# A two-layer graph network kernel: two transposes taken from TensorE to VectorE blocks and DMA, weights loaded by column thirds

## The edit

- The PE stage `x_T` is gone, and `y_T` is left only for the last three units (v >= 29). In their place VectorE transposes the tile within its 32x32 blocks, four DMAs write the blocks to their places in DRAM, in runs of 32 elements (128 bytes), and one DMA loads the transposed tile into SBUF.
- The low halves of x^T from unit 4 on and of y^T up to unit 28 are computed by GpSimd instead of VectorE.
- Weights are laid out and loaded by column thirds instead of row thirds, so that the products for q and k wait for one third each; there are two staging buffers instead of three.
- All five lists of steps are ordered anew (54 instead of 56 warm steps).

```diff
-WSLOTS, NSTAGE, BANKS = 8, 3, 6
+WSLOTS, NSTAGE, BANKS = 8, 2, 6
+LATE, EARLY = UNITS - 3, 4
...
+        y_low = lambda v: (g_yTl, v + 1) if v < LATE else (d_yTl, v - LATE + 1)
+        x_low = lambda v: (d_xTl, v + 1) if v < EARLY else (g_xTl, v - EARLY + 1)
...
             def load_x_T(v):
 
                 if v >= NXT:
-                    sp.wait_ge(d_xTl, v - (NXS if v >= NTAIL + NXS else NXT) + 1)
-                dma(x_T_tile(v), I["xT"][v]).then_inc(s_xT[v % NXT], 16)
+                    sp.wait_ge(*x_low(v - (NXS if v >= NTAIL + NXS else NXT)))
+                if half(v):
+                    sp.wait_ge(s_xb, 64 * (v - GRAPHS + 1))
+                dma(x_T_tile(v), x_turned[v - GRAPHS] if half(v) else I["xT"][v]).then_inc(s_xT[v % NXT], 16)
+
+            def turn_x(v):
+                sp.wait_ge(d_xb, v + 1)
+                turn(x_turned[v], xb[:, :], s_xb)
+
+            def turn_y(v):
+                sp.wait_ge(d_yb, v + 1)
+                turn(y_turned[v], yb[:, :], s_yb)
+
+            def load_y_T(v):
+                sp.wait_ge(s_yb, 64 * (v + 1))
+                if v > 0:
+                    sp.wait_ge(g_yTl, v)
+                dma(yT[:, :, :], y_turned[v]).then_inc(s_yT, 16)
...
+            def turn(to, blocks, done):
+                for q in range(4):
+                    dma(to.rearrange("(a r) t (q s) -> q r t a s", a=4, q=4)[q],
+                        blocks[32 * q:32 * q + 32, :].rearrange("r (t a s) -> r t a s", t=KT, a=4)).then_inc(done, 16)
...
-            def x_T(v):
-                if v == GRAPHS:
-                    pe.wait_ge(s_ident, 16)
-                pe.wait_ge(s_x[v % NX], 16 * (v // NX + 1))
-                if ("x_T", v) in freed:
-                    pe.wait_ge(*freed["x_T", v])
-                ps = bank["x_T", v]
-                for t in range(KT):
-                    done = tr(ps[:, t * 128:(t + 1) * 128], x[:, v % NX, t * 128:(t + 1) * 128], ident[:, :])
-                done.then_inc(p_xT, 1)
-
             def q_T_01(v):
-                pe.wait_ge(d_xTl, v + 1)
-                if v % GRAPHS < 2:
-                    weights_in(6 * half(v) + 1)
+                pe.wait_ge(*x_low(v))
...
                 for f in range(2):
+                    if v % GRAPHS < 2:
+                        pe.wait_ge(d_wl[f], 6 * half(v) + 1)
                     done = pair_T(ps[:, f * 256:(f + 1) * 256], Wq, v, f)
...
             def y_T_high(v):
-                act.wait_ge(p_yT, v + 1)
...
-                av(yTh[:, v % NYT, :, :], t3(bank["y_T", v]), ACT.Copy).then_inc(a_yTh, 1)
+                if v < LATE:
+                    act.wait_ge(s_yT, 16 * (v + 1))
+                else:
+                    act.wait_ge(p_yT, v - LATE + 1)
+                av(yTh[:, v % NYT, :, :], yT[:, :, :] if v < LATE else t3(bank["y_T", v]), ACT.Copy).then_inc(a_yTh, 1)
...
+            def y_blocks(v):
+                dve.wait_ge(d_y, v + 1)
+                if v > 0:
+                    dve.wait_ge(s_yb, 64 * v)
+                vec.transpose(yb[:, :], y[:, v % NY, :]).then_inc(d_yb, 1)
...
+            def x_blocks(v):
+                dve.wait_ge(d_res, v + 1)
+                if v > 0:
+                    dve.wait_ge(s_xb, 64 * v)
+                vec.transpose(xb[:, :], tail[:, v % NTAIL, :]).then_inc(d_xb, 1)
...
+            def x_T_low(v):
+                pool.wait_ge(a_xTh, v + 1)
+                s = v % NXT
+                g.tensor_tensor(xTl[:, :, s, :], x_T_tile(v), xTh[:, :, s, :], ALU.subtract).then_inc(g_xTl, 1)
+
+            def y_T_low(v):
+                pool.wait_ge(a_yTh, v + 1)
+                g.tensor_tensor(yTl[:, v % NYT, :, :], yT[:, :, :], yTh[:, v % NYT, :, :], ALU.subtract).then_inc(g_yTl, 1)
```

More of the change, by code:

```diff
@@ L30 @@
[L30 to L34, removed]
@@ new lines @@
+logits1@12:5 probs_T1@15 h_proj@13:4 gat_probs_T0@11:3 qk_T_2@17:0 gate_proj@13:4 scores@16 weighted_T@11:3
+context@15:0 src_dst@13:4 gat_probs_T1@12:2 o_back@11:3 gat_probs_T2@12:5 v_proj@17:1 out_proj@15:4 probs_T1@16
+logits0@13:2 logits2@13:1 gat_probs_T0@12:5 probs_T0@16 h_proj@14:0 gate_proj@14:3 scores@17 context@16:5
+weighted_T@12:1 logits1@13:4 gat_probs_T2@13:0 v_proj@18:3 o_back@12:5 src_dst@14:1 gat_probs_T0@13:2 k_T_01@19:0
+q_T_01@19:1 probs_T0@17 logits2@14:3 logits0@14:2 probs_T1@17 out_proj@16:0 qk_T_2@19:4 logits1@14:1 gat_probs_T1@13:5
@@ new lines @@
+gat_probs_T1@18:5 v_proj@23:1 o_back@17:2 out_proj@21:4 weighted_T@18:3 logits2@19:5 logits0@19:1 probs_T1@22
+probs_T0@22 gat_probs_T1@19:0 h_proj@20:2 gate_proj@20:0 scores@23 context@22:4 o_back@18:0 v_proj@24:5 src_dst@20:2
+qk_T_2@25:3 q_T_01@25:2 gat_probs_T2@19:1 logits2@20:5 logits1@20:3 logits0@20:4 probs_T0@23 gat_probs_T0@19:2
+h_proj@21:0 probs_T1@23 k_T_01@25:1 out_proj@22:2 scores@24 src_dst@21:0 weighted_T@19:5 context@23:1
+gat_probs_T2@20:3 gat_probs_T1@20:4 o_back@19:2 v_proj@25:0 gate_proj@21:5 gat_probs_T0@20:3 logits1@21:4 logits0@21:2
@@ new lines @@
+v_proj@28:5 h_proj@24:1 context@26:5 scores@27 gat_probs_T1@23:4 gate_proj@24:1 q_T_01@29:0 gat_probs_T2@23:3
+src_dst@24:5 gat_probs_T0@23:1 o_back@22:2 out_proj@26:4 h_proj@25:5 probs_T0@27 logits0@24:2 logits2@24:0
+logits1@24:3 probs_T1@27 qk_T_2@29:1 k_T_01@29:5 weighted_T@23:0 context@27:1 scores@28 src_dst@25:5 o_back@23:0
+gate_proj@25:4 v_proj@29:3 gat_probs_T2@24:5 logits0@25:4 logits2@25:2 gat_probs_T1@24:1 out_proj@27:0 probs_T1@28
+logits1@25:3 gat_probs_T0@24:1 probs_T0@28 h_proj@26:5 gate_proj@26:1 scores@29 weighted_T@24:4 context@28:1
@@ new lines @@
+logits0@30:2 src_dst@31:3 weighted_T@29:4 warm@31:6 warm@32:6 warm@33:6 warm@34:6 warm@35:6 warm@36:6 warm@37:6
+logits1@31:5 o_back@29:3 gat_probs_T1@30:4 logits0@31:0 logits2@31:1 warm@38:6 warm@39:6 warm@40:6 warm@41:6 warm@42:6
+warm@43:6 gat_probs_T2@30:2 warm@44:6 gat_probs_T0@30:4 gate_proj@31:2 warm@45:6 warm@46:6 weighted_T@30:4
+gat_probs_T0@31:3 gat_probs_T1@31:0 o_back@30:2 warm@47:5 warm@48:5 gat_probs_T2@31:5 warm@49:4 warm@50:4 warm@51:4
+weighted_T@31:5 warm@52:0 warm@53:0 o_back@31:0
@@ new lines @@
+gat_probs_T_out0@2 gat_probs_T_out2@2 y_T_high@4 leaky2@3 gat_probs_T_out1@2 leaky1@3 probs_T_out0@6 leaky0@3
+x_T_high@11 qk_out_2@9 gat_exp2@3 probs_T_out1@6 h_tanh@4 gat_exp4@3 gat_exp5@3 weighted_T_out@2 context_high@6
+gat_exp3@3 gate_tanh@3 att_exp1@7 att_exp0@7 gat_probs_T_out2@3 elu_exp@2 k_out_01@9 gat_exp0@3 gat_exp1@3
+probs_T_out1@7 gat_probs_T_out1@3 leaky2@4 leaky1@4 gat_probs_T_out0@3 y_T_high@5 leaky0@4 gate_tanh@4 gat_exp4@4
+probs_T_out0@7 gat_exp2@4 gat_exp3@4 q_out_01@11 h_tanh@5 gat_exp0@4 gat_exp5@4 weighted_T_out@3 gat_exp1@4
@@ new lines @@
+gat_probs_T_out1@5 x_T_high@14 leaky1@6 gat_probs_T_out0@6 context_high@9 att_exp0@10 weighted_T_out@5 att_exp1@10
+leaky0@7 leaky2@7 elu_exp@5 y_T_high@8 gat_exp2@6 gat_exp3@6 gate_tanh@7 gat_exp4@7 qk_out_2@13 gat_exp5@7 h_tanh@8
+probs_T_out0@10 leaky1@7 probs_T_out1@10 gat_probs_T_out1@6 gat_exp0@7 gat_exp1@7 gat_exp2@7 gat_exp3@7
+weighted_T_out@6 context_high@10 gat_probs_T_out1@7 x_T_high@15 gat_probs_T_out2@7 att_exp0@11 elu_exp@6 leaky2@8
+leaky0@8 att_exp1@11 k_out_01@13 leaky1@8 gat_probs_T_out0@7 gat_exp0@8 y_T_high@9 gat_exp1@8 q_out_01@15
@@ new lines @@
+weighted_T_out@7 gat_exp4@8 gate_tanh@8 probs_T_out1@11 h_tanh@9 gat_exp2@8 probs_T_out0@11 gat_exp3@8 elu_exp@7
+gat_exp5@8 gat_probs_T_out1@8 gat_probs_T_out0@8 context_high@11 att_exp1@12 gat_probs_T_out2@8 y_T_high@10
+att_exp0@12 weighted_T_out@8 leaky1@9 leaky0@9 gate_tanh@9 leaky2@9 h_tanh@10 qk_out_2@15 gat_exp2@9 gat_exp3@9
+gat_exp0@9 gat_exp1@9 weight_high2@8 gat_exp4@9 gat_exp5@9 weight_high0@8 probs_T_out1@12 probs_T_out0@12
+gat_probs_T_out0@9 gat_probs_T_out1@9 weight_high1@8 gat_probs_T_out2@9 elu_exp@8 att_exp1@13 context_high@12
@@ new lines @@
+gat_exp4@11 gat_exp5@11 weight_high0@10 q_out_01@17 att_exp1@15 att_exp0@15 gat_probs_T_out1@11 weight_high2@10
+elu_exp@10 gate_tanh@12 leaky2@12 y_T_high@13 gat_probs_T_out2@11 k_out_01@17 leaky0@12 gat_exp4@12 gat_exp5@12
+h_tanh@13 probs_T_out0@15 leaky1@12 gat_exp0@12 gat_probs_T_out0@11 probs_T_out1@15 qk_out_2@17 gat_exp1@12
+gat_exp2@12 x_T_high@18 gat_exp3@12 weighted_T_out@11 context_high@15 att_exp1@16 att_exp0@16 gat_probs_T_out1@12
+y_T_high@14 elu_exp@11 gat_probs_T_out2@12 gate_tanh@13 probs_T_out1@16 leaky2@13 leaky0@13 weight_high1@10
@@ new lines @@
+gat_exp1@16 k_out_01@21 weighted_T_out@15 gat_exp4@16 gat_exp5@16 context_high@19 att_exp1@20 elu_exp@15
+gat_probs_T_out2@16 att_exp0@20 gat_probs_T_out1@16 gat_probs_T_out0@16 leaky1@17 leaky2@17 y_T_high@18 leaky0@17
+weighted_T_out@16 gate_tanh@16 gat_exp4@17 gat_exp5@17 h_tanh@18 gate_tanh@17 probs_T_out0@20 x_T_high@24
+probs_T_out1@20 gat_exp0@17 gat_exp1@17 context_high@20 gat_exp2@17 x_T_high@25 gat_probs_T_out0@17 gat_exp3@17
+gat_probs_T_out2@17 y_T_high@19 att_exp1@21 leaky0@18 att_exp0@21 elu_exp@16 qk_out_2@23 leaky2@18 h_tanh@19
@@ new lines @@
```

(109 more changed lines are left out.)

616 lines of the change are left out of this document (267 added, 349 removed).

## The program it belongs to

```python
x = layernorm(x + L0(x))          # attention: softmax(mask(q k^T)) v, then @ Wf
x = layernorm(x + L1(x, adj))     # graph attention
x = layernorm(x + L2(x))
x = layernorm(x + L3(x, adj))

def L1(feat_in, adj):
    h = einsum('bnd,ade->bane', feat_in, W)          # 12 heads of 32
    th = tanh(h)
    attn = leaky(th @ w_src + (th @ w_dst)^T)
    attn = softmax(where(~adj, -999.0, attn))
    out = elu(attn @ h + b)
    gate = sigmoid(feat_in @ H_w.T + H_b)
    return gate * out + (1 - gate) * feat_in
```

## Baseline

| | before |
|---|---|
| time, median of 3 runs (lowest to highest) | 537.29 us (537.24 to 537.58) |
| the profiled execution: its time, its span | 537.1 us, 535.2 us |
| spans of the 8 cores | 532.6 to 535.2 us |
| TensorE matmuls busy | 521.1 us, 97% of the span |
| ScalarE busy | 476.2 us, 89% |
| VectorE busy | 465.7 us, 87% |
| GpSimd busy | 298.4 us, 56% |
| TensorE share of the chain that ended last | 86% |
| low half of y^T on VectorE (L1037), 32 times | 17.6 us, 549 ns each |
| low half of x^T on VectorE (L983), from PSUM 16 times, from SBUF 13 times | 545 ns, 627 ns each |
| DMA packets, moved | 19266, 27.06 MB |

### Profiler output for the unedited kernel

One profiled execution on the slowest core, in us unless ns is written; L12 is line 12 of the kernel. 1 busy time (PEld: TensorE's weight loads), 2 busy tenths in 40 slices (PEclk: granted clock), 3 DMA queues, 4 the chain that ended last, 5 costly groups with the idle time before them and its releaser, 6 DMA issues.

```text
span 535.2 us, 15990 instructions; the slowest of 8 cores (532.6 to 535.2 us)
## 1 busy us (share of the span) xinstructions
PE 521.1 (97%) x5160; PEld 483.8 (90%) x5160; DVE 465.7 (87%) x1268; ACT 476.2 (89%) x1765; POOL 298.4 (56%) x482
## 2 busy tenths in 40 slices
PE   8999999999999999999999999999999999999993
PEld 8989989999999999999999999999999999998772
DVE  3576898989989999989999899898989889899986
ACT  4666899998899999999998999998899799999893
POOL 0035637574565576665655655667565528577652
PEclk9999999999999999999999999999999999999997
DMA  7985012220211210102101010001100111000001
GB/s 194 229 255 135 2 33 76 76 61 3 61 47 31 59 33 21 34 29 61 32 31 32 18 31 18 32 32 32 31 18 16 33 32 33 16 19 15 19 32 61
DMA packets 19266, 27.06 MB, mean 51 GB/s; under 512 B 3504, under 2 KB 18736, under 8 KB 19184
## 3 DMA queue, kind: packets, MB, share of 16 engines
q1 hardware_dynamic: 19184, 26.03, 17.4%
HBM read 19.44 MB, written 6.29 MB: 48 GB/s over the span
## 4 chain that ended last, share of the span: by engine, by line
PE 86%; DMA 5%; ACT 5%; issue 1%; DVE 1%; SPq 1%; POOL 1%; POOLq 0%; ACTq 0%; DVEq 0%
PE W L601 12%; PE W L602 12%; PE W L603 12%; PE W L764 7%; PE W L592 5%; PE W L594 5%; PE W L593 5%; PE S L682 5%; PE W L778 4%; PE W L703 4%; PE W L754 4%; PE S L689 4%; DMA xT<-in_xT 3%; ACT L L909 2%; PE W L721 2%; PE W L788 2%
## 5 line engine op out<-in xcount | busy, mean ns | idle before, releaser
L909 ACT ACTIVATE L<-W,mG 128x128 f32<-128x128 f32 x384 | 141.3, 418 | 2.7 <-DVE mG L1089 2.1
L1185 POOL TENSOR_TENSOR pT<-pT,rT 128x384 f32<-128x384 f32 x64 | 53.6, 855 | 99.6 <-DVE rT L1007 99.5
L909 ACT ACTIVATION_READ_ACCUMULATOR L<-W,mG 128x1 f32 x384 | 98.0, 259 | 0.0
L1080 DVE COPY_PREDICATED_SCALAR W<-nota,masked 128x512 f32 x96 | 70.9, 744 | 11.0 <-ACT W L898 10.5
L1201 POOL TENSOR_TENSOR hw<-th,rows 128x768 f32<-128x768 f32 x32 | 59.1, 1845 | 37.7 <-ACT th L893 37.0
L860 ACT ACTIVATE pT<-S,mT 128x128 f32<-128x128 f32 x192 | 69.5, 404 | 1.0 <-DVE mT L1000 0.8
L1089 DVE TENSOR_REDUCE mG<-W 128x4 f32<-128x512 f32 x96 | 65.1, 681 | 1.1
L917 ACT ACTIVATE ptG<-W 128x512 f32<-128x512 f32 x96 | 59.6, 638 | 5.5 <-PE W L764 5.2
L898 ACT ACTIVATE W<-W 128x512 f32<-128x512 f32 x96 | 57.2, 619 | 1.1 <-PE W L754 0.8
L764 PE MATMUL W<-ident,L 128*128 128x128 f32 x384 | 57.1, 274 | 0.8 <-ACT L L909 0.5
L1000 DVE CUSTOM_DVE_ANT_0 S<-S,nota 128x128 f32<-128x128 f32 x192 | 49.9, 316 | 1.7 <-PE S L682 1.6
(11 more groups left out here) (167 smaller groups left out, 1877.7 us busy)
## 6 DMA issues: line engine op xcount, KB each, us to landing
x<-in_x SPq DMA_DIRECT2D x16, 192.0 KB, 3.5
mid<-tail SPq DMA_DIRECT2D x16, 192.0 KB, 2.4
x<-mid SPq DMA_DIRECT2D x16, 192.0 KB, 2.6
out<-tail SPq DMA_DIRECT2D x16, 192.0 KB, 2.0
xT<-in_xT SPq DMA_DIRECT2D x13, 192.0 KB, 3.5
ws<-in_L_gnn_Wq SPq DMA_DIRECT2D x6, 192.0 KB, 5.6
ws<-in_L_gnn_Wk SPq DMA_DIRECT2D x6, 192.0 KB, 6.2
ws<-in_L_gnn_Wv SPq DMA_DIRECT2D x6, 192.0 KB, 7.0
```

The lines of the kernel that those rows point to most:

```text
L909: done = av(L[:, v % NL, a, :], bank[f"logits{t}", v][:, i * 128:(i + 1) * 128], ACT.Exp, bias=mG[:, v % NG, a:a + 1], accum_out=lG[:, v % ...
L1080: vec.copy_predicated(four(bank[f"logits{t}", v][:, :]), nota[:, v % GRAPHS, :].unsqueeze(1).to_broadcast([128, GB, 128]), masked[:, :].un ...
```

## Expected

The prediction took TensorE to bound the kernel where the change acts: 537.3 us, less 15 for removed transpositions, plus 4 for waits, gives 526 us, with 516 to 540 us in 8 of 10 cases.

## Timing with the edit

Change in run time: +7.5%.

The kernel became slower: 578.7 us (577.6 to 585.4) against 537.4 us (537.2 to 537.6), a ratio of 1.075 with a 95% interval of 1.073 to 1.077. Ratios leave out executions in which the cores of one die ran at a lower clock than the others, and so do the 577.9 us that stand for the change among the experiments and the 563.2 us of the run without the wait for the dst rows. The profiled execution took 577.6 us, its slowest core 575.6 us.

The account below looks back on a forecast made before the run.

Parts of the forecast that it names:

- 15 us off TensorE: TensorE's own path: removing 29 transpositions of y and 16 of x saves about 45 x 0.33 = 15 us.
- lies elsewhere: Added work falls outside TensorE's path: VectorE gains 45 block transposes and loses 57 low halves, GpSimd gains 57 operations.
- The rival: DMA engines: two turns of 7.5 us fill 15 of some 16.5 us per first-half unit; 545 us; slower given 0.28.
- the third of the gain lost in waits: Steady work: ScalarE nearly a second bound, so a third is lost in waits between ScalarE, VectorE and TensorE; sum takes 4.
- the start counted as zero: DMA-bound start: column thirds free first q products earlier, but turns and the missing staging buffer crowd queues; net zero.
- as forecast: Steady work: squeezing 15 us out of roughly 440 us brings ScalarE to about 97%.

## Afterwards

### Why the prediction was wrong

The prediction took 15 us off TensorE and gave 4 back for waits, 526 us in all, with a range of 516 to 540. The kernel took 578.7 us (577.9 in the comparisons below), 41 us more than before instead of 11 less. A turn, below, is the group of four DMAs that write one tile, transposed in its 32x32 blocks, to DRAM; the dst rows are a DMA of 9 KB that the attention logits of each unit need. SyncE issues both.

- **The step that failed: that what is added "lies elsewhere" than on TensorE's path.** The prediction costed the change's work on VectorE, GpSimd and ScalarE, and the bytes on the DMA engines, but gave no time to the queue that issues the DMAs. That is the main cause of the outcome: each transposition is four DMAs that take 0.605 us each to issue on SyncE's in-order queue, 180 issues or 109 us, and 26 us more in which the queue stands until the blocks have landed. With the round trip through DRAM kept but each turn written by one DMA in whole rows, issue 0.32 us, the kernel took 535.7 us; the blocks land untransposed there, with the same bytes.
- **Why queue time became kernel time.** Two things that TensorE needs pass that queue. y^T arrives 8 us after VectorE's transpose in the turn at 310 us, where TensorE's transposes took 0.34 us; the small DMA of the dst rows is issued behind the turns, in that turn 1.3 us after they were ready. With y^T no longer awaited, all DMAs kept, the kernel took 554.0 us; with the dst rows no longer awaited it took 563.2 us. The savings, 23.9 and 14.7 us, the second known only to within 10 us, make 39 of the 42 us that the turns cost.
- **The rival, 545 us by DMA engines filled with 128-byte packets, was on the right side with the wrong mechanism.** It took the 78 ns of a mean packet before for the short ones, and reckoned the DMA engines 90% full in the first half. The 78,480 added packets took (0.314 x 575.6 - 0.174 x 535.2) x 16 / 78,480 = 18 ns each, and from 140 to 240 us the DMA engines are 34% busy. All short packets under one issue per turn gave 541.9 us, four issues of whole rows 545.4, both together 577.9: the short runs lengthen each issue (0.605 us, in whole rows 0.42), which is dear only where there are four of them. That the dst rows queue behind the turns came true, but in SyncE's issuing and not in the DMA engines.
- **Two terms of the sum were mis-sized: the third of the gain lost in waits, and the start counted as zero.** (A third of 15 is 5 us; the sum takes 4.) With the transposition made free of DMA and TensorE, all else kept, the kernel took 534.1 us: 3.3 us gained (ratio 0.994), not 11. The start is some 5 us of what is missing: up to 60 us TensorE stood still for 7.7 us in that run, before for 2.6. The two staging buffers, the column thirds and the new orders were not tried apart, so which of them costs it stays open. In the steady part ScalarE was at 96 to 97%, as forecast, and VectorE at 94 to 95%, and TensorE's busy time over the whole kernel fell by only 7.7 us, from 521.1 to 513.4, where the chain of waits had given the removed transposes 15. TensorE's 100% busy before was therefore not proof that each microsecond taken off it would be gained; that ScalarE and VectorE hold it back is argued from their shares, not shown by a run. In these orders the change could have gained 3 us had its DMAs cost nothing.
- **What held.** VectorE's block transpose took 0.57 us (0.5 to 0.6 estimated), GpSimd's low halves 1.01 and 1.02 us, and GpSimd stayed at 62% of the span.
- **The clock, a part that followed from the waits.** The mean granted clock fell from 0.995 to 0.978; after a stop of 2.2 us matmuls of 0.18 us took 0.32 us, the lower level of 1.2 GHz. An estimated 10 of the 41 us went this way, if all that lacks from the full clock is time at 1.2 GHz: 2 x 0.022 x 575.6 = 25 us at that level, half of it lost, less the same for before. No run held the clock up while the waits stayed, so that share is argued and not shown.

The Trainium skill says in "DMA: Bandwidth & Descriptors", section "Issuing engines are not separate DMA queues", that the sequencer's time to initiate a DMA is usually small relative to the DMA itself. For one DMA of a turn the trace has 0.605 us of issue beside 2.2 us to landing, about a quarter; but the four issues of a turn add up to 2.4 us, as long as the landing. The Trainium skill also says, on the same page under "Rules for kernel authors", that transfers under 64 KB are mostly overhead and should be coalesced; the runs agree, with 545.4 us for four DMAs of 48 KB and 535.7 us for one of 192 KB.

### What to carry to other kernels

Before moving work to DMA, write down the issuing queue like any other engine: number of DMAs times the issue time of the nearest row in the trace, plus the waits for landing that the queue has to hold, and then look for small urgent DMAs that share it. An engine shown as 100% busy is worth its removed work only if the next engines have room: where two others are above 90%, make the operation free in an experiment first, and only then design how to move it. Slack in a fixed order hides the first delays entirely (42 us of queue time cost nothing here) and then none of them, so costs measured one at a time do not add up.

### What the runs showed of the hardware that was not expected

- The issue time of a DMA on SyncE went with its form, not with its size. A write of rows of 1536 bytes took 0.32 us when the queue had just been waiting and 0.42 us right behind another DMA, with 128 rows as with 32: of the four in one turn of whole rows the first took 0.32 us, each of the others 0.42. A write in runs of 128 bytes took 0.60 us in either place, with 384 runs (0.605) as with 1536 (0.603).
- A write of 1536 runs of 128 bytes landed 3.5 us after its issue, the same 192 KB in whole rows after 1.9 us.
